# First attention: the product with the values of a head pair directly behind the next scores

## The diff under test

At an even step TensorE issues the product with the values before the transposes and before the side jobs of the step, and no longer behind them. The lags stay as they are, and so do all waits.

```diff
                     if name != "tail" and h % hpc == 0:
                         scores_of(name, pair, local, h)
+                    if (back := lagged(name, local, h, LAG_V)) is not None and back[1] % 2:
+                        values(name, pair, *back)
                     if (back := lagged(name, local, h, LAG_T)) is not None:
                         turn(name, pair, *back)
                     for j in plan.of(name, pair, (local, h)):
                         job(name, pair, j)
-                    if (back := lagged(name, local, h, LAG_V)) is not None and back[1] % 2:
-                        values(name, pair, *back)
```

## The program it belongs to

```python
q = (query @ Wq + bq).reshape(b, sq, N_HEAD, KEY_DIM)
k = (key @ Wk + bk).reshape(b, key.shape[1], N_HEAD, KEY_DIM)
v = (value @ Wv + bv).reshape(b, value.shape[1], N_HEAD, VALUE_DIM)
scores = jnp.einsum('bqhd,bkhd->bhqk', q, k) / TEMP
attn = jax.nn.softmax(scores, axis=-1)
out = jnp.einsum('bhqk,bkhd->bqhd', attn, v).reshape(b, sq, N_HEAD * VALUE_DIM)
out = out @ Wo + bo + residual
```

## Baseline

| what | before |
|---|---|
| median of 3 runs | 1681.12 us (1679.77 to 1681.75) |
| profiled execution, its own time | 1682.11 us |
| its span | 1680.4 us |
| TensorE (PE) busy, 100 to 400 us, inside the first attention | 296.35 of 300.00 us |
| VectorE (DVE) busy, same stretch | 174.43 us |
| ScalarE (ACT) busy, same stretch | 149.47 us |
| granted TensorE clock, same stretch | 1.00 |

### One profiled run, no edit

One profiled execution on the slowest core, in us unless ns is written; L12 is line 12 of the kernel. 1 busy time (PEld: TensorE's weight loads), 2 busy tenths in 40 slices (PEclk: granted clock), 3 DMA queues, 4 the chain that ended last, 5 costly groups with the idle time before them and its releaser, 6 DMA issues. The chain is left out here.

```text
span 1680.4 us, 33926 instructions
## 1 busy us (share of the span) xinstructions
PE 1445.3 (86%) x12036; PEld 1264.2 (75%) x12036; DVE 989.8 (59%) x2337; ACT 900.3 (54%) x2314; POOL 497.9 (30%) x529
## 2 busy tenths in 40 slices
PE   1899999999999999971999996136999999749998
PEld 0778888888887878761999996026888888639998
DVE  6455656565656555563444443564777777656666
ACT  3455445544554455431888885125888877622222
POOL 4112222232222222233656564750122112130000
PEclk9999999999999999985999998557999999869999
DMA  4211111111111110003766662118887787151100
GB/s 156 92 35 35 40 40 40 40 39 40 40 40 40 40 38 8 6 11 103 273 224 239 231 237 72 54 55 155 148 155 141 139 149 134 18 192 40 50 11 20
DMA packets 100331, 151.85 MB, mean 90 GB/s; under 512 B 25942, under 2 KB 86942, under 8 KB 99878
## 3 DMA queue, kind: packets, MB, share of 16 engines
q1 hardware_dynamic: 96070, 143.11, 31.9%
q0 software_dynamic: 4096, 6.57, 1.4%
HBM read 124.24 MB, written 41.91 MB: 99 GB/s over the span
## 5 line engine op out<-in xcount | busy, mean ns | idle before, releaser
L966 ACT ACTIVATE a_probs<-a_ps_scores,a_minus_max 100x361 f32<-100x361 f32 x256 | 144.7, 565 | 192.1 <-DVE a_minus_max L1029 192.1
L1590 DVE TENSOR_REDUCE a_minus_max<-a_ps_scores 100x1 f32<-100x361 f32 x256 | 133.2, 529 | 79.3 <-PE a_ps_scores L1416 77.3
L1029 DVE TENSOR_REDUCE a_minus_max<-a_ps_scores 100x2 f32<-100x722 f32 x128 | 116.2, 908 | 105.0 <-PE a_ps_scores L845 104.1
L1036 DVE COPY a_probsT<-a_ps_probsT 121x600 f32<-121x600 f32 x128 | 99.9, 780 | 131.4 <-PE a_ps_probsT L854 131.4
L1520 ACT ACTIVATE a_probs<-a_ps_scores,a_minus_max 100x361 f32<-100x361 f32 x256 | 147.1, 576 | 21.9 <-DVE a_minus_max L1590 20.9
L854 PE MATMUL a_ps_probsT<-identity,a_probs 100*121 100x100 f32 x768 | 142.9, 295 | 1.3 <-DVE a_probsT L1036 1.1
L854 PEld LDWEIGHTS a_ps_probsT<-identity,a_probs 100*121 100x121 f32 x768 | 100.4, 183 | 49.3 <-issue 32.6
L103 PE MATMUL a_ps_ring<-a_ctxT_hi,a_wk_hi 128*128 128x362 f32 x320 | 119.6, 374 | 11.6 <-DVE a_xn_plus_bo L1075 3.7
L1425 PE MATMUL a_ps_probsT<-identity,a_probs 100*121 100x100 f32 x768 | 121.4, 267 | 3.1 <-DVE a_probsT L1596 2.9
L1425 PEld LDWEIGHTS a_ps_probsT<-identity,a_probs 100*121 100x121 f32 x768 | 116.9, 187 | 7.0 <-issue 5.8
L103 PE MATMUL a_ps_ring<-a_wv_hi,a_ctxT_hi 128*121 128x512 f32 (+1 forms) x288 | 113.4, 394 | 0.4 <-DVE a_kT_lo L1610 0.2
(11 more groups left out here) (377 smaller groups left out, 4597.6 us busy)
## 6 DMA issues: line engine op xcount, KB each, us to landing
e_w_raw<-in_moe_w_dram SPq DMA_DIRECT2D x80, 512.0 KB, 6.5
a_keys_stacked<-keys_scratch SPq DMA_DIRECT2D x96, 181.0 KB
moe_x_scratch<-in_ctxT_dram SPq DMA_DIRECT2D x16, 1008.0 KB
a_ctx_raw<-in_ctxT_dram SPq DMA_DIRECT2D x33, 361.0 KB, 7.1
e_gate<-gates_scratch SPq DMA_DIRECT2D x4, 1600.0 KB, 7.0
keys_scratch<-a_kT_hi SPq DMA_DIRECT2D x16, 362.0 KB, 8.4
keys_scratch<-a_kT_lo SPq DMA_DIRECT2D x16, 362.0 KB, 9.2
e_x_rows<-moe_x_scratch SPq DMA_DIRECT2D x20, 256.0 KB, 2.8
```

The source lines that it names most:

```text
L966: act.activation(probs[h % 4][:, 0:SC], s_ps[h % 2][0:S, 0:SC], ACT.Exp, bias=minus_max[:, h % 4:h % 4 + 1], accum_out=row_sum[:, local, h ...
L1029: dve.tensor_reduce(minus_max[:, h % 4:h % 4 + 2], s_both[0:S, :, 0:SC], AX.X, ALU.max, negate=True).then_inc(neg_max, 1)
L1036: dve.tensor_copy(pT[h // 2 % 2][:], t_both[0:KR, :, 0:KT * S].rearrange("k a (t s) -> k a t s", s=S))\
L1590: dve.tensor_reduce(minus_max[:, h % 4:h % 4 + 1], s_ps[score_bank(local, h)][0:S, 0:SC], AX.X, ALU.max, negate=True).then_inc(neg_max, 1)
```

## A guess before measuring

The prediction took TensorE, busy 296 of 300 us, to set the pace, so only its gaps and waits counted. Waits of 5.8 us gone less 3.4 us new made about 2 us won: 1679 us, 8 chances in 10 for 1672 to 1686.

## On the chip

Faster: a run takes 1.4% less time than it did.

The kernel with the change takes 1657.07 us (median of 4 runs, 1655.29 to 1660.19), against 1680.44 us for the kernel before (4 runs, 1676.26 to 1681.75): a ratio of 0.986, 95% interval 0.9842 to 0.9878, or 23.4 us won. The prediction was 1679 us, and 1672 us was the lower end of its range.

The account below looks back on a forecast made before the run.

Parts of the forecast that it names:

- the gaps would only change owners: Around scores, values and transposes on TensorE: the same gaps with their owners exchanged, so nothing in sum.
- The first half: Behind the scores: values now follow there, with the same gap the transposes' first weight load had, 0.25 us.
- The second: Behind a K job: the second head's transposes now follow there, with the same gap the values had, 0.23 us.
- That transposes behind values show no gap: Profile reading before the change: transposes behind values show no gap, used in expecting nothing in sum.
- The K job ended 0.67 us later: Even step on TensorE: the K job ends later by the time of the values, 0.67 us.
- both effects foreseen from that: From the later K job: up to 5.8 us of VectorE waits go; late ScalarE costs 3.4 us.
- The waits for banks of the ring: Two VectorE waits, 3.2 and 2.6 us, each at most 0.5 us long: up to 5.8 us go.
- ScalarE's exponents became late for the next scores in the lightest steps: Slack 0.38 us against 0.67 us shift: some 0.3 us wait, 8 times, 2.4 us; copying steps may add 1 us.
- The prediction's sum: Whole kernel: 5.8 us less 3.4 us, about 2 us won.
- Its way to the other side: Even batches without Q job: slack eaten, 0.2 us in 50 of 128 pairs, half the ring's waits gone; 7 us lost, 1688 us.

## Review

### Why the prediction was wrong

**The main cause.** TensorE loses time each time it goes between products on the whole array and products on half of its rows or columns. The scores of a head pair use halves of the rows, the product with the values halves of the columns, transposes and projections (the K job, which makes the keys, is one) the whole. Before, there were four such changes to a head pair; with the values directly behind the scores there are three. One change less saves 0.18 us: from start to start, the values, both heads' transposes and the gaps ahead of them took 1.86 us before and 1.68 us after in each pair, and 128 pairs make 23.0 us of the 23.4 us won. Where the same part of the array is used again, the next weights are loaded during the running product: behind a K job the transposes' weight load began 0.17 us ahead of them, while behind the values it began together with them. The Trainium skill states under "TensorEngine Tiling (Array Packing)", Key Properties, that a change of the tiling mode drains TensorE. These traces agree in that each such change costs time, 0.14 to 0.19 us by the starts of single products; that a drain is what takes it, they do not show.

**Shown from three sides.** With the transposes put between scores and values, so that only the fourth change came back, the kernel took 1677.4 us, near the 1681.5 us of the kernel before beside it. With the values moved the other way, to directly ahead of the next scores for three of four pairs, it took 1665.3 us, although the K job was then as early as before. With the values' product made 128 columns wide in the old order (which gives another result), the gap between K and values fell from 0.25 to 0.17 us and the transposes behind the values from 0.34 to 0.26 us, under the same semaphore waits. What stays open is whether the chip looks at the mode as such or at the width of the weights; all products on the whole array had over 64 rows and columns of weights here. Nor did a run give the scores the whole array: the price of the changes next to them rests on the starts alone.

**The step that failed** is that the gaps would only change owners: values would follow the scores, the second head's transposes would follow a job, "so nothing in sum". That put at nothing a term of 23.0 us. The first half held (0.26 us behind the scores for either). The second was an expectation without a row: a weight load behind a K job was taken to be like that of the values behind a K job, 0.23 us. It is not; the transposes follow K as another K product would, after 0.17 us, and then save another 0.10 us (three of them take 0.24 us and not 0.34), their weight load having begun 0.17 us ahead. That transposes behind values show no gap was also misread: no idle time is marked there, but 0.19 us were lost inside time that counts as busy, 0.09 us ahead of the first transpose and 0.10 us between it and the second.

**The trace of before had the number.** In the very first head pair there were no values yet, and so its second transposes stood behind a K job. The PE's timeline of the kernel before, columns as above:

```profile
74.35 0.33 PE L105 MATMUL a_ps_ring<-a_ctxT_hi,a_wk_lo 128*128 128x362 f32 x1
74.52 0.46 PE L854 MATMUL a_ps_probsT<-identity,a_probs 100*121 100x100 f32 x3
74.76 0.47 PE L103 MATMUL a_ps_ring<-a_wv_hi,a_ctxT_hi 128*121 128x512 f32 x1
...
78.23 0.33 PE L105 MATMUL a_ps_ring<-a_ctxT_hi,a_wk_lo 128*128 128x362 f32 x1
78.48 0.74 PE L869 MATMUL a_ps_o<-a_probsT,a_values 121*64 121x100 f32 x12
79.15 0.56 PE L854 MATMUL a_ps_probsT<-identity,a_probs 100*121 100x100 f32 x3
79.49 0.48 PE L103 MATMUL a_ps_ring<-a_wv_hi,a_ctxT_hi 128*121 128x512 f32 x1
```

K to transposes to V job is 0.17 and 0.24 us there, against 0.25 us from K to values and 0.34 us for the transposes four us later. The difference, 0.18 us, times 128 pairs is the result.

**What was right.** The K job ended 0.67 us later, and both effects foreseen from that came. The waits for banks of the ring (3.2 and 2.6 us) vanished, 5.8 us as predicted. ScalarE's exponents became late for the next scores in the lightest steps: 5.5 us in 9 waits, where 3.4 us were predicted. Those are the waits up to 640 us; over the whole first attention 6.7 us of waits for banks went and 6.3 us of waits for exponents came (1.9 us before, 8.2 us after). Either way the two are worth 0.3 or 0.4 us, within the noise of the runs. The prediction's sum was built from these two alone, and its 2 us of gain are not what was won.

**Its way to the other side** (slack eaten in most steps, 7 us lost) did not come: up to 640 us the exponents held up the scores 9 times, not in 50 pairs.

### What to carry to other kernels

On an engine that is busy throughout, count the changes between whole-array products and products on half of the rows or columns, and put the partial ones next to each other; half-row and half-column products side by side cost one change less than with a whole-array product between them. Price a new neighbourhood by a place in the trace where it already stands, such as the first or last round of a loop, and take start-to-start distances, since a matmul row hides its lost time in its busy time. Before a gap is said to move, look for the pair of products that will stand there.

### What the runs showed of the hardware

- Going between whole and partial use of the array cost 0.14 to 0.19 us, at both ends of the change: some 0.09 us ahead of the first product behind it (K to values 0.254 us, K to K 0.165 us), and 0.05 us (values) or 0.10 us (transposes) between that product and the second. Idle time is no measure of it: the timeline marks 0.23 us of it on the weight path ahead of values behind a K job, where 0.14 us were lost, and none ahead of transposes behind values, where 0.19 us were lost.
- Going straight from half rows to half columns cost no more than going from half rows to the whole, 0.14 us against 0.18 us.
- Half-column products of two heads take half the time: six of them with 64 columns each took 0.67 us to the next start, the changes at their ends included, six with 128 columns 1.31 us. The two halves start together: single starts come in twos 0.007 us apart, one such pair every 0.086 us; the whole-width rows start one by one, every 0.112 us.
